# A two-FFN attention block on one core: expert outputs scattered with accumulation into the result, instead of a combine stage that gathers them

**Profile.** One profiled execution on the slowest core, in us unless ns is written; L12 is line 12 of the kernel. 1 busy time (PEld: TensorE's weight loads), 2 busy tenths in 40 slices (PEclk: granted clock), 3 DMA queues, 4 the chain that ended last, 5 costly groups with the idle time before them and its releaser, 6 DMA issues. The chain is left out here.

```text
span 3581.1 us, 60146 instructions
## 1 busy us (share of the span) xinstructions
PE 2947.4 (82%) x20041; PEld 1634.7 (46%) x20041; DVE 1728.5 (48%) x3482; ACT 1310.2 (37%) x2698; POOL 846.7 (24%) x687
## 2 busy tenths in 40 slices
PE   4798152569999999999999999999999999375992
PEld 4576132324444444444444444444444444164772
DVE  5354464135555455455454555554545555244444
ACT  1343230124444444444444444444444444102441
POOL 4001410114214223042141331421313214013004
PEclk9999575579999999999999999999999999676996
DMA  4432622132231331422313313233143131443333
GB/s 147 164 128 83 203 76 64 64 105 78 63 102 43 112 92 49 111 71 74 101 39 111 93 53 107 67 82 102 34 115 89 55 107 59 152 150 133 124 112 101
DMA packets 166421, 341.85 MB, mean 95 GB/s; under 512 B 39447, under 2 KB 104825, under 8 KB 159511
## 3 DMA queue, kind: packets, MB, share of 16 engines
q1 hardware_dynamic: 151292, 306.71, 28.4%
q0 software_dynamic: 8960, 27.23, 2.2%
q10 hardware_dynamic: 5915, 4.59, 0.4%
HBM read 183.75 MB, written 65.11 MB: 69 GB/s over the span
## 5 line engine op out<-in xcount | busy, mean ns | idle before, releaser
L1568 DVE TENSOR_REDUCE a_parts<-a_psM 128x1 f32<-128x512 f32 (+3 forms) x1560 | 824.9, 554 | 632.5 <-PE a_psM L1808 455.3
L1734 ACT ACTIVATE a_prob<-a_psS 128x512 f32<-128x512 f32 (+3 forms) x1536 | 733.4, 490 | 909.8 <-PE a_psS L1822 726.2
L1842 PE MATMUL a_psO<-a_prob,a_V 128*64 128x512 f32 (+3 forms) x3072 | 597.2, 500 | 0.0
L1805 PE MATMUL a_psM<-a_K,a_Q 96*128 96x512 f16 (+3 forms) x780 | 250.6, 332 | 47.3 <-DVE a_parts L1568 30.0
L1818 PE MATMUL a_psS<-a_Q,a_K 99*128 99x512 f16 (+3 forms) x768 | 253.5, 330 | 17.8 <-issue 11.5
L1309 POOL TENSOR_TENSOR a_o_val<-a_o_val,a_o_inv 128x1024 f32<-128x1024 f32 x48 | 111.5, 2350 | 656.5 <-DMA a_o_inv<-s_inverses 656.5
L1842 PEld LDWEIGHTS a_psO<-a_prob,a_V 128*64 128x64 f32 x3072 | 176.8, 135 | 192.8 <-issue 138.7
L1805 PE MATMUL a_psM<-a_KW,a_Q 96*128 96x512 f16 (+3 forms) x780 | 245.2, 332 | 17.8 <-DVE a_parts L1568 15.2
L1818 PE MATMUL a_psS<-a_Q,a_KW 99*128 99x512 f16 (+3 forms) x768 | 253.0, 329 | 0.0
L1819 PE MATMUL a_psS<-a_Q,a_K 96*128 96x512 f16 (+3 forms) x768 | 252.5, 329 | 0.0
L1819 PE MATMUL a_psS<-a_Q,a_KW 96*128 96x512 f16 (+3 forms) x768 | 252.2, 328 | 0.0
(11 more groups left out here) (314 smaller groups left out, 4660.6 us busy)
## 6 DMA issues: line engine op xcount, KB each, us to landing
a_Q<-a_Qs SPq DMA_DIRECT2D x204, 128.0 KB, 2.7
a_KW<-a_Ws SPq DMA_DIRECT2D x204, 128.0 KB, 2.4
a_o_inv<-s_inverses SPq DMA_DIRECT2D x51, 512.0 KB
1w<-in_L_ffn_W SPq DMA_DIRECT2D x18, 1024.0 KB, 8.9
a_W<-s_wsplit SPq DMA_DIRECT2D x18, 1024.0 KB, 5.1
a_XB<-s_xt SPq DMA_DIRECT2D x18, 1024.0 KB, 7.0
2w<-in_L_ffn_W SPq DMA_DIRECT2D x18, 1024.0 KB, 8.8
a_K<-s_kr SPq DMA_DIRECT2D x68, 256.0 KB, 3.3
```

The costliest lines, as they stand in the source:

```text
L1568: ins = dve.tensor_reduce(parts[:, k, c, i:i + 1], psM[:, before % 2, 0:w], AX, ALU.max)
L1734: act.activation(prob_of(p)[:, k, at - p % PROBS * P:end - p % PROBS * P], tile, ACT.Exp, scale=EXP_SCALE).then_inc(exp_done, 1)
L1805: last = pe.matmul(psM[:, buf, 0:w], Q[0:D, j, 0, i * P:(i + 1) * P], keys[0:D, j, 0, c * BANK:c * BANK + w], start=True, stop=not diagonal)
L1842: last = pe.matmul(psO[64 * k:64 * k + 64, a:(c + 1) * BANK], V[:, k, j, p, :], prob_of(p)[:, k, a - p % PROBS * P:(c + 1) * BANK - p % PR ...
```

**Starting point.**

| | before |
|---|---|
| median of 3 runs | 3576.81 us (3575.37 to 3578.73) |
| the profiled execution's own time | 3582.78 us |
| its span | 3581.1 us, 60146 instructions |
| PE busy | 2947.4 us (82%) |
| DVE busy | 1728.5 us (48%) |
| ACT busy | 1310.2 us (37%) |
| POOL busy | 846.7 us (24%) |
| DMA | 341.85 MB, mean 95 GB/s |

**Reference program.**

```python
def _layernorm(x, axis=-1, eps=1e-05):
    m = jnp.mean(x, axis=axis, keepdims=True)
    v = jnp.var(x, axis=axis, keepdims=True)
    return (x - m) / jnp.sqrt(v + eps)
...
    def _L0_ffn_ref(x, Wr, W1, W2):            # B, S, D = 4, 1024, 256; E = 8 experts; d_ff = 1024
        cap = int(CAP_FACTOR * B * S / E)      # 640
        t = x.reshape(-1, D)
        probs = jax.nn.softmax(t @ Wr, axis=-1)
        idx = jnp.argmax(probs, axis=-1)
        pmax = jnp.max(probs, axis=-1)
        onehot = jax.nn.one_hot(idx, E, dtype=jnp.int32)
        pos = jnp.sum(jnp.cumsum(onehot, axis=0) * onehot, axis=-1) - 1
        kept = pos < cap
        flat = idx * cap + jnp.minimum(pos, cap - 1)
        disp = jnp.zeros((E * cap, D), t.dtype).at[flat].add(t * kept[:, None].astype(t.dtype))
        ein = disp.reshape(E, cap, D)
        h = jax.nn.relu(jnp.einsum('ecd,edf->ecf', ein, W1))
        eout = jnp.einsum('ecf,efd->ecd', h, W2).reshape(E * cap, D)
        comb = jnp.where(kept[:, None], eout[flat], t)
        factor = jnp.where(kept, pmax, jnp.ones_like(pmax))
        out = (comb * factor[:, None]).reshape(B, S, D)
        return out
...
    x = x + 0.5 * _L0_ffn_ref(_layernorm(x, axis=-1), L0_ffn_Wr, L0_ffn_W1, L0_ffn_W2)
    x = x + _L0_attn_ref(_layernorm(x, axis=-1), ...)     # 16 heads, three key sets; not touched here
    x = x + 0.5 * _L0_ffn_ref(_layernorm(x, axis=-1), L0_ffn_Wr, L0_ffn_W1, L0_ffn_W2)
    return x
```

**Change tried.** The stage `combine` and the table `eout` are gone. A row in `disp` is two numbers longer: the token's number plus one (WHO) and the factor for its output (SHARE); WHO is put into the XN tile by a DMA from a new constant `c_who`. In `run_experts`, GpSimd first forms X + w_lost * XN in four batches and stores them to the result; then every finished tile of 128 expert rows is scattered with an adding DMA to the rows of the result that WHO names. `run_experts` also takes over the splitting of the attention's weights in FFN 1, a quarter in each turn of its loop, with X's space as its buffer, so that `latents` loads X again from DRAM. The first expert's weights are loaded in `route_tokens` and split at its end.

```diff
+WHO, SHARE = C, C + 1
+CX = C + 2
...
+OUT_SCALE = 1.0 / (FXSC * WSC * WSC)
...
+        "c_who": 1.0 + np.arange(N, dtype=np.float32).reshape(NT, P).T,
...
+    def load(self, engine, dram, x, e):
+        engine.dma_start(self.w1[:, e, :, :], dram["W1"].rearrange("x (k p) f -> x p k f", p=P)[bass.ds(x, 1)].rearrange("x p k f -> p (x k) f")).then_inc(self.w_in[e], 16)
+        engine.dma_start(self.w2[:, e, :, :], dram["W2"].rearrange("x (k p) c -> x p k c", p=P)[bass.ds(x, 1)].rearrange("x p k c -> p (x k) c")).then_inc(self.w_in[e], 16)
...
+        XN = sb("XN", [P, NT, CX])
...
+        route_tokens(nc, name, X, XN, w_lost, put, ew, disp, dram, consts, xin)
+        run_experts(nc, name, X, XN, w_lost, ew, disp, xout, dram, consts, weights)
...
+            sp.dma_start(XN[:, :, WHO], consts["c_who"], allow_slow_non_contiguous=True).then_inc(const_in, 16)
             sp.dma_start(wr[:, :, :], dram["Wr"].rearrange("(k p) e -> p k e", p=P)).then_inc(const_in, 16)
+            ew.load(sp, dram, 0, 0)
...
+                steps.done(dve.scalar_tensor_tensor(XN[:, tiles, SHARE], top[:, :], 0.5 * OUT_SCALE, kept[:, :], ALU.mult, ALU.mult))
...
+            for q in range(NW):
+                ew.split_lo(dve, q, 0, q + 1)
...
+            act.wait_ge(ew.w_in[0], 32)
+            for q in range(NW):
+                ew.split_hi(act, q, 0)
...
+            def load_rows(x, e):
                 sp.dma_start(rows[:, e, :, :],
                              disp.rearrange("(x s p) c -> x p s c", s=ST, p=P)[bass.ds(x, 1)].rearrange("x p s c -> p (x s) c")).then_inc(rows_in[e], 16)
-                if split_before is not None:
-                    sp.wait_ge(w_lo, split_before)
-                sp.dma_start(w1[:, e, :, :], dram["W1"].rearrange("x (k p) f -> x p k f", p=P)[bass.ds(x, 1)].rearrange("x p k f -> p (x k) f")).then_inc(w_in[e], 16)
-                sp.dma_start(w2[:, e, :, :], dram["W2"].rearrange("x (k p) c -> x p k c", p=P)[bass.ds(x, 1)].rearrange("x p k c -> p (x k) c")).then_inc(w_in[e], 16)
+            def load(x, e, turned_before, split_before):
+                sp.wait_ge(x_lo, turned_before)
+                load_rows(x, e)
+                sp.wait_ge(w_lo, split_before)
+                ew.load(sp, dram, x, e)
+            def load_weights(t, half):
+                if weights is None:
+                    return
+                sp.wait_ge(based, 16 * B)
+                sp.wait_ge(split_lo, t * sum(NP) + half * NP[0])
+                for tile, name in WEIGHT_LOADS[half]:
+                    lo, hi = WEIGHT_ROWS[tile]
+                    cut = weights[name].rearrange("(k p) n -> p k n", p=hi - lo)
+                    cut = cut.rearrange("p k (g m) -> g p k m", g=G)[bass.ds(t, 1)].rearrange("g p k m -> p (g k) m")
+                    sp.dma_start(raw[tile][lo:hi, :, :], cut).then_inc(split_in, 16)
+            def store_weights(t):
+                if weights is None:
+                    return
+                sp.wait_ge(split_lo, t * sum(NP) + sum(NP))
+                for lo, hi, a, b in ((0, P, 0, W_Q), (0, QL, W_Q, W_DK), (QL, P, W_DK, W_COLS)):
+                    sp.dma_start(weights["wsplit"][bass.ds(t, 1), lo:hi, a:b].rearrange("g p n -> p (g n)"), wide[lo:hi, a:b]).then_inc(split_out, 16)
+            load_rows(0, 0)
             with sp.Fori(0, E // PAIR) as t:
                 second, third = sp.snap(t * PAIR + 1), sp.snap((t * PAIR + 2) % E)
                 load(second, 1, t * (PAIR * NJ), t * (PAIR * NW))
+                load_weights(t, 0)
                 load(third, 0, t * (PAIR * NJ) + NJ, t * (PAIR * NW) + NW)
+                load_weights(t, 1)
+                store_weights(t)
             sp.wait_ge(rows_in[0], 16 * (E // PAIR + 1))
             sp.wait_ge(w_in[0], 32 * (E // PAIR + 1))
+            if weights is not None:
+                sp.wait_ge(split_out, 3 * G * 16)
...
-            with pool.Fori(0, E // PAIR) as t:
+            for b in range(B):
+                tiles = slice(b * GT, (b + 1) * GT)
+                pool.tensor_tensor(XN[:, tiles, 0:C], XN[:, tiles, 0:C], bcast(w_lost[:, tiles], C), ALU.mult).then_inc(mixed, 1)
+                pool.wait_ge(mixed, 2 * b + 1)
+                pool.tensor_tensor(X[:, tiles, :], X[:, tiles, :], XN[:, tiles, 0:C], ALU.add).then_inc(mixed, 1)
+                pool.wait_ge(mixed, 2 * b + 2)
+                pool.dma_start(xout.rearrange("(i p) c -> p i c", p=P)[:, tiles, :], X[:, tiles, :]).then_inc(based, 16)
+            pool.wait_ge(based, 16 * B)
+            for t in range(E // PAIR):
                 for e in range(PAIR):
-                    pool.wait_ge(res_ready, t * (PAIR * ST) + ST * (e + 1))
-                    pool.dma_start(eout.rearrange("(x s p) c -> x p s c", s=ST, p=P)[bass.ds(t * PAIR + e, 1)].rearrange("x p s c -> p (x s) c"), res[:, e, :, :]).then_inc(stored[e], 16)
+                    pool.wait_ge(sent_to, t * PAIR + (e + 1))
+                    for s in range(ST):
+                        pool.wait_ge(res_ready, t * (PAIR * ST) + (ST * e + s + 1))
+                        pool.indirect_dma_start(
+                            out=xout, out_offset=bass.IndirectOffsetOnAxis(ap=who[:, e, s:s + 1], axis=0),
+                            in_=res[:, e, s, :], in_offset=None, bounds_check=N - 1, oob_is_err=False,
+                            compute_op=ALU.add).then_inc(added[e], 16)
             for e in range(PAIR):
-                pool.wait_ge(stored[e], 16 * (E // PAIR))
+                pool.wait_ge(added[e], 16 * ST * (E // PAIR))
...
+            def split_weights(t, half, n):
+                if n == 0:
+                    act.wait_ge(split_in, t * (16 * len(WEIGHT_ROWS)) + 16 * sum(map(len, WEIGHT_LOADS[0:half + 1])))
+                    if half == 0:
+                        act.wait_ge(split_out, t * (16 * 3))
+                src, hi, _lo = pieces[half][n]
+                act.activation(hi, src, ACT.Copy, scale=WSC).then_inc(split_hi, 1)
...
+                        ew.split_hi(act, f, nxt)
                         act.wait_ge(hidden, t * (PAIR * FT) + (e * FT + f + 1))
                         act.activation(hT[:, e, 0, f, :].rearrange("p (n s) -> p n s", n=2), psH[:, f % 2, :, 0:HC],
                                        ACT.Relu).then_inc(h_hi, 1)
-                    act.wait_ge(stored[e], t * 16)
+                    for piece in range(NP[e] if weights is not None else 0):
+                        split_weights(t, e, piece)
+                    act.wait_ge(added[e], t * (16 * ST))
+                    act.wait_ge(sent_to, t * PAIR + (e + 1))
                     for s in range(ST):
                         act.wait_ge(summed, t * (PAIR * ST) + (e * ST + s + 1))
-                        act.activation(res[:, e, s, :], psO[:, (e * ST + s) % 2, 0:C], ACT.Copy,
-                                       scale=1.0 / (FXSC * WSC * WSC)).then_inc(res_ready, 1)
+                        act.activation(res[:, e, s, :], psO[:, (e * ST + s) % 2, 0:C], ACT.Identity,
+                                       scale=share[:, e, s:s + 1]).then_inc(res_ready, 1)
...
+            def label(e, loaded, freed, count):
+                dve.wait_ge(rows_in[e], loaded)
+                after(dve, added[e], freed)
+                dve.tensor_copy(share[:, e, :], rows[:, e, :, SHARE]).then_inc(shared, 1)
+                dve.tensor_scalar(empty[:, e, :], rows[:, e, :, WHO], 0.0, float(4 * N), ALU.is_equal, ALU.mult).then_inc(emptied, 1)
+                dve.wait_ge(emptied, count)
+                dve.wait_ge(shared, count)
+                dve.scalar_tensor_tensor(who[:, e, :], rows[:, e, :, WHO], -1.0, empty[:, e, :], ALU.add, ALU.add).then_inc(sent_to, 1)
+            def split_weights(t, half, n):
+                dve.wait_ge(split_hi, t * sum(NP) + (half * NP[0] + n + 1))
+                src, hi, lo = pieces[half][n]
+                dve.scalar_tensor_tensor(lo, src, WSC, hi, ALU.mult, ALU.subtract).then_inc(split_lo, 1)
+            label(0, 16, 0, 1)
...
+                    for piece in range(NP[e] if weights is not None else 0):
+                        split_weights(t, e, piece)
+                    label(nxt, t * 16 + (16 if nxt else 32), t * (16 * ST) + (0 if nxt else 16 * ST), t * PAIR + (e + 2))
...
-def combine(nc, name, X, XN, w_kept, w_lost, take, dram, xout, beside):
...
+            for b in range(B):
+                sp.dma_start(X[:, b * GT:(b + 1) * GT, :],
+                             s["x1"].rearrange("(i p) c -> p i c", p=P)[:, b * GT:(b + 1) * GT, :]).then_inc(x_in[b], 16)
...
+            dve.wait_ge(x_in[0], 16)
             normalize(0)
             for k in range(GT):
                 turned_lo(0, k)
+            for b in range(1, B):
+                dve.wait_ge(x_in[b], 16)
...
+        ffn(nc, "1", X, dram, consts, x, s["x1"], weights=dram)
```

More of the change, by code:

```diff
@@ L9 @@
 import itertools
+from dataclasses import dataclass
 from contextlib import ExitStack
```

(180 more changed lines are left out.)

33 lines of the change are left out of this document (4 added, 29 removed).

**Outcome.** The kernel now needs 1.8% less time.

| | before | after |
|---|---|---|
| median | 3577.77 us (3575.37 to 3578.81, 4 runs) | 3512.84 us (3509.46 to 3517.84, 4 runs) |
| ratio, 95% interval | | 0.9821 (0.9804 to 0.9838) |
| span of the profiled execution | 3581.1 us | 3516.0 us |
| PE busy | 2947.4 us | 2963.9 us |
| POOL busy | 846.7 us | 947.1 us |

The kernel is 65 us faster. The page's slices show where: FFN 2 now keeps PE busy to the end, and both FFNs have gaps at their start.

A forecast was written before the change was run, and what follows sets the result against it. Between routing and attention, TensorE's eight experts and then GpSimd's combine gathers were taken as the path. 3577 - 58 (FFN 2 tail) - 19 (early weights) - 50 (FFN 1 tail) + 26 (stall) + 20 (DMA) = 3496; predicted 3495 us, range 3462 to 3535.

The forecast's parts named there:

- Tail of FFN 2: End of FFN 2: of 66 us after the last store, a scatter and landing of about 8 remain; 58 saved.
- Tail of FFN 1: FFN 1, last store to latents' statistics: of 79 us, scatter tail 8 and reload about 20 remain; 50 saved.
- Early weights: Start of both FFNs: first product waits some 4 us after the first turning, not 13.5; 19 us saved in two.
- The DMA of 4096 single elements: Ahead of the router's weights in both FFNs: 256 packets an engine at 0.04 us, 10 us each, 20 in all.
- The stall in expert 0 of FFN 1: Attention's weights load only after the base is stored; TensorE stands 23 us, plus 3 us at a lower clock: 26 us.
- The step that failed: GpSimd forms and stores the base: eight operations of 2048 columns, 4.7 us each, and a landing, 44 us.
- The forecast's main risk: Adding scatters at 10 us each: five need 50 us an expert against 28, about 3850 us; chance of slower 0.06.

**Why the forecast range held, and which of its steps missed.**

The main cause of the 65 us is that the combine stage no longer stands on the path. With the expert outputs scattered by adding DMAs while TensorE works, FFN 2 ends 8.4 us after the issue of its last output instead of 65.8 (-57.4), and the latents of FFN 1 begin 26.2 us after it instead of 78.8 (-52.7). The second source is the early load of expert 0's weights: made alone on the kernel before, it gave 16 us (3577.7 to 3561.75 us). Against them the expert stages grew by 58 us in three places: 20.6 us in expert 0 of FFN 1, 20.7 us in experts 2, 4 and 6 of FFN 1, and 16.5 us in expert 0 of FFN 2. The forecast was 3495 us, in a range of 3462 to 3535; measured were 3512.84. That the time stayed inside is in part luck: 37 us of cost were not foreseen, and other terms had been charged too high.

- Tail of FFN 2, forecast as 58 us saved with 8 us left: measured 57.4 and 8.4. TensorE had nothing to do beside the gathers, and a scatter of 1.5 us with a landing of some 4 us replaced them.
- Tail of FFN 1, forecast as 50 us saved after the reload of X with the constants queued behind it: 52.7.
- Early weights, forecast as 19 us in two FFNs: the first product comes 16.5 us sooner, and routing takes 3 us more even without the new DMA of single elements. The product waited 5.6 to 5.8 us after the first transpose of the rows, not 4, as VectorE's small copy of the shares (the factors of the outputs) took 3 us under GpSimd's second operation; with GpSimd's arithmetic left out it waited 4.3 us.
- The DMA of 4096 single elements, forecast as 20 us: routing's first statistics came 2.3 us later in FFN 1 and 3.6 in FFN 2. The mean time of a packet of another queue, measured with other sizes and loads, was no price for it. The Trainium skill (DMA: Bandwidth & Descriptors, Rules for kernel authors) says that a DMA whose last dimension is strided lowers to one descriptor an element. The trace agrees, though only by a net figure, as other transfers of that queue changed too: the main hardware queue of the profile page grew by 8160 packets (151292 to 159452), against 2 x 4096.
- The stall in expert 0 of FFN 1, forecast as 26 us by a wait for the attention's weights: the time was near, 20.6 us, but by luck, as the reason was mostly another. ScalarE did wait until 151.7 us for those weights, but TensorE had by then been held back by the blocked VectorE: the hidden products of this expert took 29.3 us instead of 15.6. Of the forecast wait only 3.8 us of idle TensorE were left. With GpSimd's arithmetic left out and its stores held, that wait was 4.8 us, and this expert took 37.6 us.
- The step that failed is that GpSimd was taken to form the base, the X + w_lost * XN to which the scatters add, beside the experts at no cost but its own 44 us. Its operations block VectorE's operations with two SBUF operands: a split of a weight piece, 0.68 us as a rule, took 3.9 to 4.6, and expert 0 of FFN 2, where no other new wait of the forecast exists, took 47.8 us instead of 31.3 (44.6 in another run in which this FFN was the same). With GpSimd's arithmetic left out and the stores held until the next weights had landed, it took 31.1 us, and the kernel 3480.6 us. With the arithmetic left out and the stores at once, no split was slow, but this expert still took 44.9 us, as ScalarE then waited for weights behind the stores. The Trainium skill (SBUF — State Buffer, SBUF: two separate sides) says that VectorE and GpSimd take turns on one pair of ports, and that a VectorE operation with two SBUF inputs and a GpSimd operation that reads SBUF exclude each other for a whole instruction. The trace agrees: the slow split ended 0.55 us after the GpSimd operation, and the operation reading PSUM kept its 0.81 us.
- Missed as well: a store placed in the loading queue, which the forecast gave no term. SyncE issues in order, and the store of the split attention weights waits for VectorE's last piece, so that the weights of the expert after next left some 25 us later (7.8 us ahead of the end of expert 1 instead of 32.9). Experts 2, 4 and 6 of FFN 1 lost 20.7 us together. With that load moved ahead of the store, and nothing else changed, all ran at 27.8 us and the kernel took 3489.5 us instead of 3512.8. That the splitting itself puts 19 more pieces a turn on ScalarE and VectorE was harmless.
- The forecast's main risk was that each adding scatter takes the 10 us of one gather: they took 1.54 us. That gather of 9.95 us was no gather's price, as the median one took 1.00 us. It ended 0.9 us after a chain of 32 VectorE operations that ran beside it, in FFN 1 of the kernel before as well as in FFN 2. A scatter of 0.97 us grew to 10.78 us in the same way when the same chain was moved beside it, and ended 0.85 us after it.

The sum: 81 us were forecast and 65 measured. 37 us of cost were missed (16.5 and 20.7) and the early weights gave 5.5 us less; the DMA of single elements was charged 14 us too high and the stall 5, the tails gave 2 us more, and the stages that the change leaves alone were 5.5 us shorter. No run explains these 5.5 us; the same stages took 2751.5 to 2758.2 us in the other runs, against 2755.5 here.

What stays open: how expert 0 would run with the base's arithmetic kept but free of the blocking. Forming it on VectorE at the end of routing did not give it (3522.7 us), as it blocked one of GpSimd's scatters for 10 us and put the stores ahead of the weights; no run tried to spread it over the experts. Nor did a run keep the arithmetic and hold only the stores, so the 16.5 us were not divided between the two.

**What to carry to other kernels.**

Work that moves off the critical path still uses a queue, a port and the DMA engines: before moving it, look at what runs beside it at its new place, first at VectorE operations with two SBUF operands beside GpSimd, and at its copies within SBUF, then at loads that would be issued behind it. In a queue that issues in order, place loads that are free to go ahead of stores that wait for a result. A price for a new operation should come from a row in which that operation ran undisturbed, neither from a queue's mean nor from the worst row of a group.

**What the hardware showed beyond what was expected.**

- The blocking between VectorE and GpSimd goes both ways: splits of 0.68 us lasted up to 4.58 us beside GpSimd operations of 3.6 to 4.5 us, and an indirect DMA that GpSimd prepares in 0.97 us lasted 10.78 us beside a chain of VectorE operations of 12.75 us. Not every indirect DMA beside such a chain is held: the one before it took 1.28 us, and why is open.
- A VectorE copy with one SBUF input is held too: 128x5 took 3.19 and 2.95 us beside GpSimd's addition, and 0.16 us elsewhere.
- An adding scatter of 128 rows of 1 KB costs GpSimd 1.54 us, against 0.97 us for a plain one of 1032 B rows, and lands 2.7 to 8.5 us after its issue.
- Four stores of 1 MB, issued together from 1.4 us ahead of two loads of 1 MB, delayed ScalarE's first use of what was loaded: it waited 14.6 us for it, against 3.7 us with the stores held back. That was worth 19 us to the kernel (3499.61 against 3480.57 us).
